# Causal attention steps of the second batch: the first batch's middle chain in the maxima's PSUM banks, scores on three banks up to step 6

### Which function is being tuned?

```python
x = x + attn_a(layernorm(x), W, b)      # causal, 16 heads of width 8, x is [2, 1024, 128]
x = x + ffn(layernorm(x), wq8, ws, bias)# rows quantised to integers, times int8 weights
x = x + attn_b(layernorm(x), ...)       # 16 heads of width 64, windows of 128 plus 32 picked rows
x = x + ffn(layernorm(x), wq8, ws, bias)

def attn_a(x, W, b):
    q, k, v = split(x @ W.T + b)
    att = where(tril, q @ k.T / sqrt(8), -inf)
    return softmax(att) @ v
# attn_b: h = rmsnorm(x) * norm_w; scores = h @ scorer_w; idx = top_k(scores, 32)
```

### What does the change do?

The products `xt`, `mu0`, `mu1`, `ht0`, `ht1`, `sc0`, `sc1` of the first batch no longer go to bank 6: each takes one turn in the ring of the two bank pairs, between maxima units and gathers, in TensorE's order. A unit two turns later waits until that product has been read. Each of them gets semaphores of its own. Scores of steps 4, 5 and 6 rotate over banks 4, 5 and 6, those of step 7 over 4 and 5. The later items `sp`, `hg`, `kg`, `vg0` and `vg1` stay in bank 6, and the wait for the last exponential there moves from `xt` to `sp`. The planned times of some of the chain's items, and the scale of all of them for the first batch (1.9 to 1.85), are changed. Left out below are places where `RING[...]` became `COUNT[...]`, the count of maxima and gathers alone, in a wait.

```diff
@@ -144,13 +144,19 @@
 F_POOL += [("om", 47.0), ("kt0", 67.6), ("kt1", 77.0)]
 
 
+
+F_FIRST = {"xt": 18.5, "xc": 18.8, "mu0": 20.2, "ac00": 20.5, "ac01": 20.51, "mu1": 21.3, "ac10": 21.6, "ac11": 21.61,
+           "ad00": 21.1, "ad01": 21.8, "ad10": 22.5, "ad11": 23.4, "hc0": 36.3, "hc1": 37.8, "sv0": 39.8, "sv1": 41.8}
+AMONG_MAXIMA = ("xt", "mu0", "mu1", "ht0", "ht1", "sc0", "sc1")
+
+
 def f_time(b, offset):
 
     if b == 1:
         return START_B + 8.0 + 1.45 * offset
     if offset >= TOP:
         return start_a(STEPS_A - 1) + 1.0 + offset - TOP
-    return gather_time(GROUPS - 1) + 3.5 + 1.9 * offset
+    return gather_time(GROUPS - 1) + 3.5 + 1.85 * offset
 
 
 
@@ -204,7 +210,7 @@
 
 
 def f_items(table):
-    return [(f_time(b, offset), "f", name, b) for b in range(BATCH) for name, offset in table]
+    return [(f_time(b, F_FIRST.get(name, offset) if b == 0 else offset), "f", name, b) for b in range(BATCH) for name, offset in table]
 
 
 def g_items(table):
@@ -270,13 +276,19 @@
 
 
 
-RING = {}
+
+RING, COUNT, RING_KEYS = {}, {}, []
 for _what, _name, _at in PE_ORDER:
     if _what == "a" and _name in ("max", "gather"):
-        RING[_name, _at] = len(RING)
-
-
-SCORE_BANK = {(q, u): 4 + (q * NU + u) % (3 if q < GROUPS else 2) for q in range(STEPS_A) for u in range(NU)}
+        COUNT[_name, _at] = len(COUNT)
+        RING[_name, _at] = len(RING_KEYS)
+        RING_KEYS.append((_name, _at))
+    elif _what == "f" and _at == 0 and _name in AMONG_MAXIMA:
+        RING["f", _name, _at] = len(RING_KEYS)
+        RING_KEYS.append(("f", _name, _at))
+
+
+SCORE_BANK = {(q, u): 4 + (q * NU + u) % (3 if q < STEPS_A - 1 else 2) for q in range(STEPS_A) for u in range(NU)}
 
 
 def unit_before(q, u):
@@ -306,6 +318,8 @@
 PROJECT_USES = list(_uses)
 _turn = 0
 for _what, _name, _at in PE_ORDER:
+    if _what == "f" and _at == 0 and _name in AMONG_MAXIMA:
+        continue
     if _what == "f" and _at == 0:
         place((_what, _name, _at), 6)
     elif _what == "b" and _name in PROJECTIONS and _at == 0:
@@ -505,6 +519,8 @@
         varied, rooted, guessed, root_found = sem("varied"), sem("rooted"), sem("guessed"), sem("root_found")
         tile_guessed, tile_stepped, tile_root_found = sem("tile_guessed"), sem("tile_stepped"), sem("tile_root_found")
         last_varied, last_rooted, kept_busy = sem("last_varied"), sem("last_rooted"), sem("kept_busy")
+        among_ready = {n: sem(f"{n}_ready") for n in AMONG_MAXIMA}
+        among_taken = {n: sem(f"{n}_taken") for n in AMONG_MAXIMA}
         bank_ready = [sem(f"bank{i}_ready") for i in range(8)]
         bank_taken = [sem(f"bank{i}_taken") for i in range(8)]
 
@@ -539,19 +555,25 @@
         block = whole.enter_context(nc.Block())
 
         def ready(engine, key):
+            if key in RING:
+                engine.wait_ge(among_ready[key[1]], 1)
+                return PS[:, 2 * (RING[key] % 2), :]
             bank, n = SPOT[key]
             engine.wait_ge(bank_ready[bank], n + 1)
             return PS[:, bank, :]
 
         def taken(engine, key):
+            if key in RING:
+                engine.wait_ge(among_taken[key[1]], 1)
+                return
             bank, n = SPOT[key]
             engine.wait_ge(bank_taken[bank], n + 1)
 
         def taken_by(key):
-            return bank_taken[SPOT[key][0]]
+            return among_taken[key[1]] if key in RING else bank_taken[SPOT[key][0]]
 
         def ready_by(key):
-            return bank_ready[SPOT[key][0]]
+            return among_ready[key[1]] if key in RING else bank_ready[SPOT[key][0]]
 
         def load_part(engine, q, side, part):
 
...
@@ -854,12 +876,12 @@
                     src = src.rearrange("p b (h w) -> p (b h) w", w=wide) if nh // per == 1 or per * wide == BANK else src
                 else:
                     src = PS[:, 2 * s:2 * s + 2, :].rearrange("p b n -> p (b n)")[:, 0:wide][:, None]
-                dve.wait_ge(max_scored, r + 1)
+                dve.wait_ge(max_scored, COUNT["max", (q, k)] + 1)
                 dve.tensor_reduce(neg[:, q % 2, h0:h0 + nh, t], src, X, ALU.max, negate=True).then_inc(max_drained, 1)
 
             def split_maxima(q):
 
-                dve.wait_ge(max_drained, RING["max", (q, NM - 1)] + 1)
+                dve.wait_ge(max_drained, COUNT["max", (q, NM - 1)] + 1)
                 np_ = nparts[:, q % 2]
                 dve.tensor_copy(np_[:, :, 0], neg[:, q % 2]).then_inc(neg_chain, 1)
                 dve.wait_ge(neg_chain, q * 4 + 1)
...
@@ -1325,8 +1347,20 @@
 
         @block.tensor
         def _(pe):
+            def turn_free(r):
+
+                if r >= 2:
+                    before = RING_KEYS[r - 2]
+                    if before[0] == "f":
+                        taken(pe, before)
+                    else:
+                        pe.wait_ge(max_drained, COUNT[before] + 1)
+
             def free(key):
 
+                if key in RING:
+                    turn_free(RING[key])
+                    return PS[:, 2 * (RING[key] % 2), :]
                 bank, n = SPOT[key]
                 if n:
                     pe.wait_ge(bank_taken[bank], n)
@@ -1387,8 +1421,7 @@
                         pe.wait_ge(bank_taken[bank], PROJECT_USES[bank])
                 if k == 0:
                     pe.wait_ge(loaded[i], LOADS * (q // STACKS + 1))
-                if r >= 2:
-                    pe.wait_ge(max_drained, r - 1)
+                turn_free(r)
                 if k == NM:
                     if q == 0:
                         keep_busy(8)
@@ -1489,8 +1522,6 @@
 
                 key = ("f", name, i)
                 if name == "xt":
-                    if i == 0:
-                        pe.wait_ge(exped, LAST_IN_BANK_6 + 1)
                     pe.wait_ge(rounded, 2 * (i + 1))
                     turned(key, range(TILES))
                 elif name[:2] == "mu":
@@ -1512,6 +1543,8 @@
                     bank = free(key)
                     pe.matmul(bank[0:1], scw[:], hT[i][:, BANK * k:BANK * (k + 1)], start=True, stop=True).then_inc(ready_by(key), 1)
                 elif name == "sp":
+                    if i == 0:
+                        pe.wait_ge(exped, LAST_IN_BANK_6 + 1)
                     pe.wait_ge(indexed, i + 1)
                     pe.wait_ge(consts, 2)
                     bank = free(key)
...
```

More of the change, by code:

```diff
@@ L587, in load_rows @@
             def load_rows(q):
-                sp.wait_ge(max_drained, RING["max", (q, NM)] + 1)
+                sp.wait_ge(max_drained, COUNT["max", (q, NM)] + 1)
                 for h in range(QUAD):
@@ L677, in add @@
                 cols = slice(32 * g, 32 * (g + 1))
-                pool.wait_ge(max_drained, RING["gather", (q, 0)] + 1)
+                pool.wait_ge(max_drained, COUNT["gather", (q, 0)] + 1)
                 pool.tensor_tensor(xs[:, i, :, cols], xs[:, i, :, cols], yg[:, q % 2], ALU.add).then_inc(added_y, 1)
@@ L874, in copy_rows @@
                 r = RING["max", (q, NM)]
-                dve.wait_ge(max_scored, r + 1)
+                dve.wait_ge(max_scored, COUNT["max", (q, NM)] + 1)
                 if q >= 2:
@@ L890, in divide @@
                 src = PS[:, 2 * s:2 * s + 2, :].rearrange("p b (t h d) -> p (b t) h d", t=HALF, h=QUAD)
-                dve.wait_ge(max_scored, r + 1)
+                dve.wait_ge(max_scored, COUNT["gather", (q, 0)] + 1)
                 dve.reciprocal(ainv[:], src[:, :, :, HD_A]).then_inc(inverted, 1)
@@ L1561, in project @@
                         pe.wait_ge(wv_in, 16)
-                        pe.wait_ge(max_drained, RING["max", (STEPS_A - 1, NM)] + 1)
-                        pe.wait_ge(max_drained, RING["gather", (STEPS_A - 2, 0)] + 1)
+                        pe.wait_ge(max_drained, COUNT["max", (STEPS_A - 1, NM)] + 1)
+                        pe.wait_ge(max_drained, COUNT["gather", (STEPS_A - 2, 0)] + 1)
                 bank = free(key)
@@ L1582, in scores_b @@
                     if s == 1:
-                        pe.wait_ge(max_drained, RING["gather", (STEPS_A - 1, 0)] + 1)
+                        pe.wait_ge(max_drained, COUNT["gather", (STEPS_A - 1, 0)] + 1)
                     if s == 0:
```

### Where does the old version spend its time?

The page is one execution under the profiler, slowest core; times in us unless marked ns, Lnnn a source line. Parts: engine busy times, 40 slices in busy tenths (PEclk is TensorE's granted clock), DMA queues, the critical chain, the costliest instruction groups (busy, mean ns, idle before and its releaser), DMA issues.

```text
span 668.0 us, 13359 instructions
## 1 busy us (share of the span) xinstructions
PE 594.2 (89%) x4872; PEld 360.3 (54%) x4872; DVE 440.6 (66%) x1256; ACT 393.6 (59%) x852; POOL 253.1 (38%) x486
## 2 busy tenths in 40 slices
PE   5699899999999897997999979799997989998974
PEld 3353334444443342432547757567776767776763
DVE  6459477877879686856656768369557565455554
ACT  2640366766665574556567656666556756765762
POOL 3150206132233552854021666933335333344341
PEclk9799699999998998979999999999998989998998
DMA  3345103133413040000000000000000000000000
GB/s 91 59 68 79 19 1 57 20 104 109 60 30 45 17 58 2 2 0 2 1 2 1 3 0 2 2 1 1 1 2 0 18 1 17 2 1 17 1 1 17
DMA packets 13686, 15.29 MB, mean 23 GB/s; under 512 B 2574, under 2 KB 8593, under 8 KB 13621
## 3 DMA queue, kind: packets, MB, share of 16 engines
q1 hardware_dynamic: 13351, 14.17, 11.3%
q10 hardware_dynamic: 270, 0.26, 0.3%
HBM read 3.67 MB, written 1.05 MB: 7 GB/s over the span
## 4 chain that ended last, share of the span: by engine, by line
PE 57%; DVE 20%; ACT 8%; POOL 7%; issue 5%; DMA 2%; ACTq 0%; SPq 0%; POOLq 0%; DVEq 0%
PE PS L1456 9%; DVE neg L858 8%; PE PS L1410 7%; PE PS L1435 7%; PE PS L1570 6%; PE PS L1592 4%; PE PS L1607 4%; PE PS L1566 4%; PE PS L1639 3%; PE PS L1648 3%; DVE pr L1048 2%; ACT probs L1226 2%; PE PS L1354 2%; PE PS L1630 2%; POOL z L708 2%
## 5 line engine op out<-in xcount | busy, mean ns | idle before, releaser
L1226 ACT ACTIVATE probs<-PS 128x512 f32<-128x512 f32 (+1 forms) x304 | 160.7, 576 | 120.7 <-PE PS L1435 117.4
L858 DVE TENSOR_REDUCE neg<-PS 128x1 f32<-128x640 f32 (+7 forms) x176 | 172.7, 1026 | 69.3 <-PE PS L1413 68.6
L664 POOL TENSOR_SCALAR_AFFINE_SELECT probs<-probs 128x128 f32<-128x128 f32 (+2 forms) x176 | 60.7, 349 | 164.2 <-ACT probs L1226 160.7
L1435 PE MATMUL PS<-qst,kst 75*128 75x512 bf16 (+3 forms) x384 | 103.0, 340 | 13.5 <-ACT probs L1226 8.9
L1295 ACT ACTIVATE pr<-pr,nmin 128x160 f32<-128x160 f32 x256 | 90.0, 419 | 28.0 <-DVE nmin L1048 28.0
L1410 PE MATMUL PS<-kst,qst 72*128 72x512 bf16 (+3 forms) x384 | 101.7, 342 | 5.3 <-DVE neg L858 3.1
L1048 DVE CUSTOM_DVE_ANT_0 pr<-PS,masks 128x160 f32<-128x160 f32 x256 | 66.0, 319 | 39.7 <-PE PS L1592 39.5
L1456 PE MATMUL PS<-probs,va 128*16 128x512 f32 (+3 forms) x768 | 76.6, 517 | 2.5 <-POOL probs L664 2.5
L1435 PEld LDWEIGHTS PS<-qst,kst 75*128 75x128 bf16 x384 | 32.1, 100 | 60.9 <-ACT probs L1226 33.5
L1060 DVE TENSOR_REDUCE sums<-pr 128x6 f32<-128x960 f32 (+1 forms) x48 | 49.9, 1039 | 22.2 <-ACT pr L1295 21.6
L777 POOL TENSOR_TENSOR prg<-pr,inv 128x192 f32<-128x192 f32 (+1 forms) x45 | 21.7, 482 | 109.8 <-DVE inv L1062 109.6
(11 more groups left out here) (186 smaller groups left out, 859.5 us busy)
## 6 DMA issues: line engine op xcount, KB each, us to landing
qst<-parts SPq DMA_DIRECT2D x72, 64.0 KB
kst<-parts SPq DMA_DIRECT2D x69, 64.0 KB
xs<-in_L_attn_a_x_dram SPq DMA_DIRECT2D x2, 512.0 KB, 5.9
out_dram<-xs SPq DMA_DIRECT2D x3, 256.0 KB, 2.2
qst<-nT SPq DMA_DIRECT2D x32, 6.0 KB
wk<-in_L_attn_b_w_k_dram SPq DMA_DIRECT2D x1, 512.0 KB, 3.7
wv<-in_L_attn_b_w_v_dram SPq DMA_DIRECT2D x1, 512.0 KB, 4.5
wq<-in_L_attn_b_w_q_dram SPq DMA_DIRECT2D x1, 512.0 KB, 5.4
```

The lines of the kernel that those rows point to most:

```text
L664: pool.affine_select(out=v, in_=v, compare_op=ALU.is_ge, fill=zero, base=0, pattern=[[0, nh], [1, P]], channel_multiplier=-1).then_inc(mas ...
L858: dve.tensor_reduce(neg[:, q % 2, h0:h0 + nh, t], src, X, ALU.max, negate=True).then_inc(max_drained, 1)
L1226: act.activation(probs[:, at % PROB_SLOTS, 0:nh * wide], PS[:, SCORE_BANK[q, u], 0:nh * wide], ACT.Exp).then_inc(exped, 1)
L1435: mm = pe.matmul(PS[:, bank, n * wide:(n + 1) * wide], kst[i][0:MROWS, h0 + n, P * j:P * (j + 1)], qst[i][0:MROWS, h0 + n, lo_:lo_ + wide] ...
```

### How long did it take before?

| | us |
|---|---|
| time, median of 3 | 667.58 (667.55 to 669.77) |
| profiled execution, its own time | 669.85 |
| its span in the trace | 668.0 |
| TensorE / VectorE / ScalarE / GpSimd busy | 594.2 / 440.6 / 393.6 / 253.1 |
| gather of step 3, of step 4, of step 5, of step 6 starts at | 200.05, 237.86, 275.17, 314.13 |
| last gather ends about | 355.6 |

### What did the forecast say?

TensorE was taken to set the pace, losing time to waits and a lowered clock. Savings of 4 + 2 + 1 us less 3 us for turns gave 4 us saved: 663.8 us predicted, range 658.5 to 668.5.

### Faster or slower?

Run time went up by 0.88%.

| kernel | median us (range, runs) | ratio to the kernel before, 95% interval |
|---|---|---|
| before | 668.88 (664.49 to 670.50, 14) | |
| changed | 675.08 (667.89 to 676.66, 14) | 1.0088, 1.0061 to 1.0114 |

The changed kernel is slower, by more than its interval.

A forecast was written before the change was run, and what follows sets the result against it.

The forecast's parts named there:

- The waits of scores for exponentials: Steps 4 to 6: the third score bank removes 5.8 us of these waits, of which two thirds, 4 us, was counted.
- The 2.0 us for which the second linear product waited until the first had been read: Step 5: two bank pairs instead of one bank remove this wait; 2 us, plus 1 us of the low clock behind it.
- The chain's seven turns in the maxima's banks: First batch's chain in the maxima's ring: each turn loses 0.4 us, hard for VectorE to make up; 3 us charged.
- the forecast's way to slower: Turns hold up the maxima over 1 us each, eating 8 to 10 us against 7 gained: 670 us; slower had chance 0.14.
- GpSimd's late masks and the lowered clock of steps 4 and 6: Both assumed unchanged, with no saving or cost counted; the masks' waits were 1.5 us in step 6.
- The 4 us saved elsewhere: Net saving 4 + 2 + 1 - 3 = 4 us, all taken as on the path since steps follow one another.

### Why was the prediction wrong?

Main cause: TensorE's granted clock. With a third score bank in steps 4 to 6, TensorE no longer stops for short waits and runs into longer ones, for GpSimd's masks, for the copy of the maxima's rows and for a DMA, and the clock is halved for more of the time: over the steps 4 to 7 of the profiled executions this takes up to 20.5 us from TensorE's rate, where it took up to 8.5 us before. TensorE was busy for 8.1 us more with the same work, and its idle time fell by only 1.0 us, which makes the steps 7.1 us longer; by the times of all executions the kernel is 0.9% slower. Four runs show it. With idle places in front of four of the waits filled by unused products, the changed kernel went from 675.1 to 666.7 us, and the median clock of its executions from 0.938 to 0.951 (0.954 in the kernel before). With scores back on two banks and everything else as changed, it took 671.0 us. With GpSimd's row operations left out, the changed kernel took 660.5 us and the kernel before 664.2 us, both at a clock of 0.954: where no mask is late, the change as a whole no longer costs time, and is likely a gain.

The Trainium skill, "TensorE: Matmul & The Clock Gate", section "A second HAM failure mode: psum-queue depth-cycling", describes a kernel that cycles through PSUM banks and whose short idle times between groups of products make the clock swing between its two levels. The traces here agree: no idle stretch of TensorE in the changed kernel's steps 4 to 7 was longer than 1.96 us, and the clock fell five times.

Point by point:

- The waits of scores for exponentials were forecast to lose two thirds of 5.8 us. They went from 5.8 us to 1.9 us in steps 4 to 6. This held, but TensorE's idle time over the steps 4 to 7 as a whole fell by only 1.0 us (17.5 to 16.5), since other waits came in their place.
- The 2.0 us for which the second linear product waited until the first had been read were forecast to go, and the fall of the clock behind them. The wait shrank to 0.4 us, and that fall went. This held for the place, but not for the reason given, the two bank pairs: with only the planned times changed and the whole chain still in bank 6, the wait was gone as well. A new fall came 11 us later, behind a wait of 1.7 us for the copy of the maxima's rows.
- The chain's seven turns in the maxima's banks were charged 3 us, and were the forecast's way to slower. With two score banks the turns and the retiming together made 1.0003 of the time before (0.9963 to 1.0043), and 2.7 us more by the medians of all executions. So they cost between nothing and what was charged, and are not the larger part of what made the kernel slower.
- The step that failed was to leave GpSimd's late masks and the lowered clock of steps 4 and 6 "as they are". Nothing in the prediction says why they should stay. Waits for masks in steps 4 to 6 grew from 2.5 to 4.3 us: in step 4 by 1.0 us, because TensorE came 0.8 us earlier to a GpSimd that was as late as ever, and in step 6 by a new one of 0.8 us. The falls of the clock behind the long ones grew from one of 3.4 us to two of 5.1 us, and the clock of steps 4 and 6 went from 0.91 and 0.91 to 0.82 and 0.87. The 4 us saved elsewhere were counted as time saved at the end, "all on the path"; in part they were time saved ahead of an engine that was not faster.
- The changed order of VectorE (moments ahead of the row copy) belongs to one of the new waits, but putting it back did not help (673.8 us): GpSimd's root operations wait for that work, its masks came later, and waits for masks in steps 5 and 6 were 4.0 us where there were 2.3.
- The prediction's terms add up to 4 us off 667.58, which is 663.6 us and not 663.8; this changes nothing.

What stays open is why the same wait is followed by a fall in one kernel and not in another. The wait of 1.68 us for the row copy brought one in the changed kernel and none in the changed kernel without GpSimd's row operations. The wait of 1.96 us for the mask in step 4 brought one in the changed kernel and none in the changed kernel with the row copy put first again. A wait of 1.5 us for a mask in step 6 came with a fall of 3.4 us before the change, of 5.1 us after it and of 6.8 us with two score banks. With only the planned times changed, the steps 4 to 7 lost up to 15.4 us to the clock in the profiled execution, and yet the times equal those before. So neither the fall nor its size can be told from one wait's length, and a single execution's sum is not exact. That idle time as a whole lowers the clock is shown; which stretch brings which fall is not.

### What carries over to other kernels?

Before taking a short wait away from the engine that sets the pace, look at what releases it next: if that releaser is fixed in time, here a mask behind two row operations of 0.78 us each, the gain can turn into a longer idle stretch, and on TensorE that may cost more in clock than it held in time. Here short waits were cheaper than fewer long ones (671.0 us with two score banks, 675.1 with three), though short ones in a row brought the clock down too. What the pair without GpSimd's row operations suggests is to bring the late releasers forward first (masks ahead of row operations), and then to add buffers; that order itself was not run. And a place where TensorE has to be idle for 1 to 2 us can be filled with unused products to a bank that is free, which here bought back 8.4 us.

### What did the runs show of the hardware?

TensorE's granted clock lost between 1.7 and 8.5 us in one fall, and stayed at half for 3 to 17 us. Falls came behind idle stretches of 1.5 to 2.0 us, but falls also came after nothing longer than 0.6 us, with several waits of 0.2 to 0.6 us in a row; the largest one, 8.5 us, was such. While the clock is low, TensorE's waits are gone (none in the changed kernel from 230 to 241 us and from 288 to 299 us), which hides the cause. Taking short waits from TensorE can make it slower, and the sign turned with the load of another engine: the same change cost 6.2 us with GpSimd's row operations and was likely a gain, 3.7 us by the medians, without them. Executions of one program differ in how often it falls: in fourteen of the changed kernel the time went from 667.9 us at a mean clock of 0.947 to 676.7 us at 0.938. A fill of a 128x256 tile on GpSimd took 0.31 us, against 1.57 us for the two row operations on the same tile.
